# Attention scores in two 64-row passes, two heads to a double bank, and three single banks for the maxima

### What is the reference?

```python
x = x + tanh(g_xattn) * xattn(layernorm(x), ctx, ctx)        # 512 queries, 1601 keys
x = x + tanh(g_ffn) * expert_attn(layernorm(x))              # 512 queries, 512 keys
# in each: q, k, v = projections; per head
attn = softmax(q @ k.T); out = attn @ v; out = out @ Wo.T + bo
```

### What does the change do?

Scores of two heads (rows 0 to 63 and rows 64 to 127) are computed side by side, in two passes that add up in the bank: 64 rows of the leading four products, then 32 rows of the last two products with the 3 rows of the maximum. The two heads lie in the two halves of a double bank, and one exponential takes both. Two double banks serve the scores and ScalarE's other jobs, three single banks VectorE's. A job of the maxima takes two single banks and is reduced by two instructions. Q, K and aT jobs fill a double bank at once, V jobs of the expert stage are cut in three. The host's plan goes by new costs and places.

```diff
-KROWS = [99, 128]
-FILL_DMAS = 6
+FIRST = 4
+HALF_ROWS = [64, 35]
+FILL_DMAS = 8
+PAIR_NS = 960
-        self.tiles = Ring(3, self.plans, ("S", "M", "xT", "aT", "Q", "K", "h", "gb"))
-        self.jobs = Ring(2, self.plans, ("max", "OT", "O", "V", "lg", "W"))
+        self.tiles = Ring(2, self.plans, ("S", "M", "xT", "aT", "Q", "K", "h", "gb"))
+        self.jobs = Ring(3, self.plans, ("max", "OT", "O", "V", "lg", "W"), wide=("max",))
-        ring = [ctx.enter_context(nc.psum_tensor(f"{tag}_ring{i}", [128, 2, 512], F32)) for i in range(2)]
-        tile = [ctx.enter_context(nc.psum_tensor(f"{tag}_tile{i}", [128, 512], F32)) for i in range(3)]
+        tile = [ctx.enter_context(nc.psum_tensor(f"{tag}_tile{i}", [128, 2, 512], F32)) for i in range(2)]
+        ring = [ctx.enter_context(nc.psum_tensor(f"{tag}_ring{i}", [128, 512], F32)) for i in range(3)]
...
-                least = max(loc[op] - ring.depth + 1, loc[after] + 1 if after else -10 ** 9)
+                least = max(loc[op] + ring.size(op) - ring.depth, loc[after] + 1 if after else -10 ** 9)
...
                         for e in range(2):
-                            j, r = 2 * e + hp, 64 * e
-                            mm = pe.matmul(slot[:, 1 - e, i * CW[c]:(i + 1) * CW[c]],
-                                           qst[r:r + 64, g, j, 128 * qt:128 * qt + 128],
-                                           kst[r:r + 64, g, j, 512 * c:512 * c + CW[c]], start=True, stop=True)
+                            r = 64 * e
+                            mm = pe.matmul(ring[jobs.slot(where, op, e)][:, i * CW[c]:(i + 1) * CW[c]],
+                                           qst[r:r + 64, g, hp, 0, 128 * qt:128 * qt + 128],
+                                           kst[r:r + 64, g, hp, 0, 512 * c:512 * c + CW[c]], start=True, stop=True)
+                            if qt == several[-1]:
+                                mm.then_inc(ring_full, 1)
...
-                    rows = KROWS[j // 2]
-                    mm = pe.matmul(bank[0:KR[kt], :], kst[0:rows, g, j, 128 * kt:128 * kt + KR[kt]],
-                                   qst[0:rows, g, j, :], start=True, stop=True)
+                    for half in range(2):
+                        for e in range(2):
+                            r = slice(64 * e, 64 * e + HALF_ROWS[half])
+                            mm = pe.matmul(bank[0:KR[kt], e, :], kst[r, g, hp, half, 128 * kt:128 * kt + KR[kt]],
+                                           qst[r, g, hp, half, :], start=(half == 0), stop=(half == 1))
...
-                    done = act.activation(prob[s % NPROB][0:KR[kt], j, :], bank[0:KR[kt], :], ACT.Exp)
+                    done = act.activation(prob[s % NPROB][0:KR[kt], hp, :, :], bank[0:KR[kt], :, :], ACT.Exp)
...
-                        out, seen = mxp[:, QT * hp + qt, :, c], slot[:, :, 0:CW[c]]
-                    done = dve.tensor_reduce(out, seen, AX.X, ALU.max)
+                    for e in range(2):
+                        dve.wait_ge(ring_full, n + 1 + e)
+                        seen = ring[jobs.slot(where, op, e)]
+                        if qt is not None:
+                            out, seen = mxp[:, QT * hp + qt, e, c:c + 1], seen[:, 0:CW[c]]
...
+                        dve.tensor_reduce(out, seen, AX.X, ALU.max).then_inc(ring_free, 1)
```

More of the change, by code:

```diff
@@ L52, with __init__, size @@
 TERMS = [(0, 0), (0, 1), (1, 0), (1, 1), (0, 2), (2, 0)]
-KROWS = [99, 128]
-FILL_DMAS = 6
+FIRST = 4
+HALF_ROWS = [64, 35]
+FILL_DMAS = 8
 NPROB = 4
+PAIR_NS = 960
+TENSOR_NS = {"V": 1750, "Q": 3430, "O": 1750, "W": 900, "OT": 850, "aT": 1700, "xT": 850, "M": 620}
+VECTOR_NS = {"V": 600, "OT": 1000, "O": 600, "W": 600, "lg": 3000}
 class Ring:
[L64 to L70, removed]
+    def __init__(self, depth, plans, members, wide=()):
+        self.depth, self.wide = depth, wide
+        self.loc, self.total = {}, {}
+        for kind, ops in plans.items():
+            n, places = 0, {}
+            for op in ops:
+                if op[0] in members:
+                    places[op] = n
+                    n += self.size(op)
+            self.loc[kind], self.total[kind] = places, n
+        self.per_iter = self.total["mid"]
+        assert self.per_iter % depth == 0, self.per_iter
+    def size(self, op):
+        return 2 if op[0] in self.wide else 1
     def base(self, b):
-        size = {kind: len(uses) for kind, uses in self.loc.items()}
-        start = size["opening"] + size["prologue"]
+        start = self.total["opening"] + self.total["prologue"]
         if isinstance(b, str):
-            return {"opening": 0, "prologue": size["opening"]}[b] if b != "tail" else self.base(B - 1) + size["last"]
+            if b == "tail":
+                return self.base(B - 1) + self.total["last"]
+            return {"opening": 0, "prologue": self.total["opening"]}[b]
         if isinstance(b, int) and b == 0:
@@ L80, in base @@
         if isinstance(b, int) and b == B - 1:
-            return self.base(B - 2) + size["nearly"]
-        return b * self.per_iter + (start + size["first"] - self.per_iter)
+            return self.base(B - 2) + self.total["nearly"]
+        return b * self.per_iter + (start + self.total["first"] - self.per_iter)
     def uses(self, b):
@@ L183, in place @@
             ops = [op for i in window for op in here[i]] + mx
-            until = n * 2 * T + sum(self.tensor_cost(op) for op in ops)
+            until = n * PAIR_NS + sum(self.tensor_cost(op) for op in ops)
             work = sum(self.vector_cost(op) for op in ops)
@@ L250, in run_stage @@
     LAST_V = ("V", len(st.v_jobs) - 1)
-    LAST_K = {c: [k for k in st.k_tiles if k[1] == c][-1] for c in range(NC)}
+    LAST_XT = st.xT_last
     ctx = ExitStack()
@@ L508, in body @@
                 if ahead:
-                    sp.wait_ge(tile_done, tiles.before(b, ("xT", 1)) + 1)
+                    sp.wait_ge(tile_done, tiles.before(b, LAST_XT) + 1)
                     sp.sem_inc(sp_past, 1)
@@ L563, in job @@
                     pe.wait_ge(fill_done[g], b * (FILL_DMAS * 16) + FILL_DMAS * 16)
-                    for i, qt in enumerate([qt] if qt is not None else range(QT)):
+                    several = [qt] if qt is not None else list(range(QT))
+                    for i, qt in enumerate(several):
                         for e in range(2):
-                            j, r = 2 * e + hp, 64 * e
-                            mm = pe.matmul(slot[:, 1 - e, i * CW[c]:(i + 1) * CW[c]],
-                                           qst[r:r + 64, g, j, 128 * qt:128 * qt + 128],
-                                           kst[r:r + 64, g, j, 512 * c:512 * c + CW[c]], start=True, stop=True)
-                elif kind == "OT":
+                            r = 64 * e
[4 more added lines that the diff above has]
+                                mm.then_inc(ring_full, 1)
+                    return
+                if kind == "OT":
                     pe.wait_ge(heads_copied, b * G + op[1] + 1)
                     for qt in range(QT):
-                        mm = pe.transpose(slot[:, 0, 128 * qt:128 * qt + 128], hsb[:, 128 * qt:128 * qt + 128], ident[:])
+                        mm = pe.transpose(slot[:, 128 * qt:128 * qt + 128], hsb[:, 128 * qt:128 * qt + 128], ident[:])
                 elif kind == "O":
-                    pe.wait_ge(tile_done, tiles.at(where, ("aT", 1)) + 1)
+                    pe.wait_ge(tile_done, tiles.at(where, ("aT",)) + 1)
                     if not cross:
@@ L590, in job @@
                         for c in range(CC):
-                            mm = pe.matmul(slot[0:KR[kt], i // 2, 256 * (i % 2):256 * (i % 2) + 256],
+                            mm = pe.matmul(slot[0:KR[kt], 256 * i:256 * i + 256],
                                            cT[:, c, 128 * kt:128 * kt + KR[kt]], wT["v"][:, c, :],
@@ L597, in job @@
                     pe.sem_inc(pe_past, 1)
-                    mm = pe.matmul(slot[0:1, 0, 0:EX], hid[:], gw2[:], start=True, stop=True)
+                    mm = pe.matmul(slot[0:1, 0:EX], hid[:], gw2[:], start=True, stop=True)
                 elif kind == "W":
@@ L602, in job @@
                     for c in range(CC):
-                        mm = pe.matmul(slot[:, 0, 256 * c:256 * c + 256], vw[:, op[1], 128 * c:128 * c + 128],
+                        mm = pe.matmul(slot[:, 256 * c:256 * c + 256], vw[:, op[1], 128 * c:128 * c + 128],
                                        uc[:, op[1], :], start=True, stop=True)
@@ L624, in tile_use @@
                     for i in range(2 * QT):
-                        mm = pe.transpose(bank[:, 64 * i:64 * i + 64].bitcast(BF16), mparts[:, i, :], identb[:])
+                        mm = pe.transpose(bank[:, 0, 64 * i:64 * i + 64].bitcast(BF16), mparts[:, i, :], identb[:])
                 elif kind in ("xT", "aT"):
@@ L631, in tile_use @@
                         pe.wait_ge(ring_free, jobs.at(where, ("OT", G - 1)) + 1)
-                    src, c = (xt if kind == "xT" else attn), op[1]
```

(64 more changed lines are left out.)

137 lines of the change are left out of this document (70 added, 67 removed).

### What did one profiled run look like?

How to read it: one execution, slowest core, us unless ns; L and a number is a source line. 1 busy time by engine, 2 the same in 40 slices (tenths; PEclk the granted TensorE clock), 3 DMA queues, 4 the chain that set the end, 5 groups by cost and what they waited for, 6 DMA issues and landing times. The chain is left out here.

```text
span 4535.7 us, 79533 instructions
## 1 busy us (share of the span) xinstructions
PE 4106.7 (91%) x23104; PEld 1420.9 (31%) x23104; DVE 3111.7 (69%) x3949; ACT 2887.8 (64%) x5155; POOL 1059.0 (23%) x1435
## 2 busy tenths in 40 slices
PE   4999999999999999999999999997589898898888
PEld 2233232332323333233332323322233333333333
DVE  5777676776766667676676767773567777777775
ACT  1666676666666666666666766676266666665666
POOL 4211213122121211212112131201323333233330
PEclk7999999999999999999999999999699999999999
DMA  5323233232333323333232332310232322323221
GB/s 168 88 77 82 81 88 95 79 78 83 87 92 97 78 82 78 93 91 92 82 78 81 91 89 77 78 43 31 93 96 95 102 92 96 103 92 102 92 93 52
DMA packets 225784, 393.42 MB, mean 87 GB/s; under 512 B 45698, under 2 KB 123010, under 8 KB 225410
## 3 DMA queue, kind: packets, MB, share of 16 engines
q1 hardware_dynamic: 225410, 388.77, 29.8%
HBM read 217.72 MB, written 170.97 MB: 86 GB/s over the span
## 5 line engine op out<-in xcount | busy, mean ns | idle before, releaser
L854 DVE TENSOR_REDUCE cross_mxp<-cross_ring 128x2 f32<-128x1024 f32 (+1 forms) x1664 | 1910.0, 1181 | 693.8 <-PE cross_ring L567 679.0
L728 ACT ACTIVATE cross_prob<-cross_tile 128x512 f32<-128x512 f32 (+1 forms) x3328 | 1791.7, 599 | 785.3 <-PE cross_tile L619 733.2
L619 PE MATMUL cross_tile<-cross_qst,cross_kst 99*128 99x512 bf16 (+3 forms) x3328 | 1102.6, 389 | 47.3 <-ACT cross_qst L743 25.2
L677 PE MATMUL cross_heads<-cross_prob,cross_vp 128*32 128x512 f32 x6656 | 887.9, 605 | 0.1
L728 ACT ACTIVATE expert_prob<-expert_tile 128x512 f32<-128x512 f32 x1024 | 566.5, 599 | 375.5 <-PE expert_tile L619 369.6
L567 PE MATMUL cross_ring<-cross_kst,cross_qst 64*128 64x512 bf16 (+1 forms) x4096 | 625.6, 343 | 122.4 <-DVE cross_mxp L854 71.8
L854 DVE TENSOR_REDUCE expert_mxp<-expert_ring 128x2 f32<-128x1024 f32 x512 | 607.4, 1219 | 142.1 <-PE expert_ring L567 131.9
L619 PEld LDWEIGHTS cross_tile<-cross_qst,cross_kst 99*128 99x128 bf16 (+3 forms) x3328 | 266.8, 98 | 861.8 <-ACT cross_prob L728 515.4
L1023 POOL COPY cross_vp<-cross_vs 128x208 f32<-128x208 f32 x256 | 81.8, 365 | 1762.8 <-DVE cross_vs L870 919.2
L567 PEld LDWEIGHTS cross_ring<-cross_kst,cross_qst 64*128 64x128 bf16 x4096 | 160.8, 93 | 818.5 <-issue 413.7
L619 PE MATMUL expert_tile<-expert_qst,expert_kst 99*128 99x512 bf16 (+1 forms) x1024 | 365.5, 394 | 21.1 <-ACT expert_qst L743 13.2
(11 more groups left out here) (168 smaller groups left out, 3293.9 us busy)
## 6 DMA issues: line engine op xcount, KB each, us to landing
cross_k<-cross_parts SPq DMA_DIRECT2D x288, 256.0 KB
cross_kst<-cross_k SPq DMA_DIRECT2D x64, 600.4 KB, 5.8
cross_cT<-in_ctxT SPq DMA_DIRECT2D x16, 1601.0 KB, 9.4
cross_kst<-cross_k SPq DMA_DIRECT2D x64, 400.2 KB, 6.6
cross_q<-cross_parts SPq DMA_DIRECT2D x96, 256.0 KB
expert_q<-expert_parts SPq DMA_DIRECT2D x96, 256.0 KB
expert_k<-expert_parts SPq DMA_DIRECT2D x96, 256.0 KB
cross_kst<-cross_k SPq DMA_DIRECT2D x64, 200.1 KB, 7.5
```

The costliest lines, as they stand in the source:

```text
L619: mm = pe.matmul(bank[0:KR[kt], :], kst[0:rows, g, j, 128 * kt:128 * kt + KR[kt]], qst[0:rows, g, j, :], start=True, stop=True)
L677: mm = pe.matmul(heads[32 * j:32 * j + 32, :], vp[g % 2][0:KR[kt], kt, VW * j:VW * j + 32], prob[s % NPROB][0:KR[kt], j, :], start=(kt == ...
L728: done = act.activation(prob[s % NPROB][0:KR[kt], j, :], bank[0:KR[kt], :], ACT.Exp)
L854: done = dve.tensor_reduce(out, seen, AX.X, ALU.max)
```

### What were the times without the change?

| | value |
|---|---|
| time, median | 4530.72 us |
| span of the profiled execution | 4535.7 us, granted TensorE clock 0.968 |
| PE (TensorE matmul) busy | 4106.7 us, 91% |
| PEld (weight load) busy | 1420.9 us, 31% |
| DVE (VectorE) busy | 3111.7 us, 69% |
| ACT (ScalarE) busy | 2887.8 us, 64% |
| POOL (GpSimd) busy | 1059.0 us, 23% |
| L854 reductions: cross of 1024 columns and rest; expert | 1910.0 us and 607.4 us busy |
| L728 exponentials: cross; expert | 1791.7 us and 566.5 us busy |

### What did the forecast say?

The prediction took TensorE to bound the kernel, before and after: 4530 us less 320 us for saved tiling changes plus 80 us for the smaller ring is 4290 us, faster by 5%, range 4180 to 4430 us.

### Faster or slower?

Change in run time: +11.5%.

The changed kernel takes 5055.19 us (5051.61 to 5058.78, 2 runs) against 4530.72 us: ratio 1.115, 95% interval 1.112 to 1.118. It is slower by 11%.

The account below looks back on a forecast made before the run.

Parts of the forecast that it names:

- TensorE bounds the kernel and loses about 0.10 us at each change of tiling: TensorE, busy for 91% of the span, loses about 0.10 us whenever its matmuls change tiling, and stays the bound.
- 2.8 changes are saved per key tile, 320 us: Scores and maxima share the 64-row tiling: 2.8 changes saved x 0.105 us x 1,088 key tiles is 320 us.
- halving the reductions adds 370 us to VectorE: About 160 ns of each reduction is fixed; halving all 2,304 takes VectorE from 3112 to 3480 us, 83% of 4210.
- the smaller ring gives back 80 us: Maxima jobs need two of three single banks, so TensorE runs ahead by one bank and waits more: 80 us given back.
- the lock-step of TensorE and VectorE: Three single banks cost TensorE another 0.16 us per job over 2,304 jobs: 370 us, time 4660 us; slower given 0.07.
- the single exponential shortens ScalarE: One exponential of 1024 columns shortens ScalarE, which waits for TensorE anyway; no time was credited.

### Why was the prediction wrong?

It forecast 4290 us with a range to 4430 us, faster by 5%; measured were 5055 us, slower by 11%. The main cause of the loss: in the change TensorE waits for a bank ahead of the maxima's matmuls for 730 us, where it was 220 us. A job of the maxima takes two of three single banks, so the next one can start only about 1.17 us after it, when the first of its reductions is done, and the change's plan puts half of the jobs closer than that. The banks alone, put into the kernel before, made it 5.4% slower (4780 us); two reductions per job in place of one, without the other banks, made 0.4% (4553 us). Order alone, in the changed kernel with its three banks kept (exactly one job of the maxima per pair of scores, the second of a key tile behind its scores), brought it from 5055 to 4705 us, all of it in the cross stage: 3489 to 3094 us, against 3174 us before. So a better order takes 350 us away; the plan of before was not run with the changed scores, so how much of the loss the change's plan made against that one is not measured.

Point by point:

- **That TensorE bounds the kernel and loses about 0.10 us at each change of tiling** held for the loss at a change; after the change TensorE was busy for 80% of the span and waited. Scores follow the maxima at 0.22 us, where it was 0.32 us. The Trainium skill, in TensorEngine Tiling (Array Packing), Key Properties, says that a change of the tiling mode drains TensorE; the trace agrees, with 0.10 us each.
- **That 2.8 changes are saved per key tile, 320 us,** was about right in the count and too high in what came. Counted over the two traces, the changes go from 5,601 to 2,788, 2,813 fewer or 2.6 per key tile, which is 295 us at 0.105 us each. With the reductions cut to 64 columns in both kernels, TensorE is busy 165 us less after the change (3876.7 against 4041.2 us). Stretches at 1.2 GHz hide a part: TensorE is busy in them for 174 us after and 97 us before, and with half of that as the price of the slow clock the estimate is about 200 us saved. What ate the other 90 us or so was not looked into.
- **That halving the reductions adds 370 us to VectorE** was mis-sized: VectorE is busy 91 us more. There are 2,176 jobs of the maxima and not 2,304, and the fixed part of 160 ns, taken from the lengths of reductions of two widths, is mostly hidden: a reduction starts before the one ahead of it has ended. From start to start it is 0.60 us for 512 columns and 1.14 us for 1024, so a job costs VectorE 0.06 us more and not 0.16 us.
- **That the smaller ring gives back 80 us** is the step that failed: TensorE's idle time ahead of the maxima grew by 510 us, 0.23 us a job. The prediction saw that TensorE would run ahead by one bank, and even named the lock-step of TensorE and VectorE as the strongest other way, but it looked at VectorE's average load of 83% and gave the lock-step 0.16 us a job. What the ring asks for is a distance: 0.39 us of matmuls, 0.69 us of reduction and 0.09 us between, which has to fit between one job and the next in TensorE's order. Only 0.66 us of work stood there inside a key tile, and 0.22 us behind a projection. With the reduction cut to 64 columns, 0.22 us, the distance was 0.70 us, and TensorE still waited 275 us, at 31% load of VectorE. Behind a projection, where the change's plan has up to four jobs in a row, VectorE also works without a pause, two reductions in 1.20 us: there its pace would hold back the third and fourth job in a larger ring too. The Trainium skill, in TensorEngine Tiling (Array Packing), PSUM Bottleneck, warns that tiling speeds up TensorE and not the emptying of its banks; here, outside such rows of jobs, the rate of emptying sufficed and the number of banks did not: with the jobs spread evenly the cross stage took 3094 us with the same reductions.
- **That the single exponential shortens ScalarE** held: 1023 ns for 1024 columns against twice 599. Its two double banks are not free, though: with one job of the maxima per pair of scores, TensorE waits 111 us in the expert stage ahead of scores, mostly (78.6 us) for a bank from which ScalarE still copies maxima.
- **The clock** was not in the prediction. The granted clock fell from 0.968 to 0.939. TensorE was busy at 1.2 GHz for 195 us before and 476 us after; with half of that as its price the slower clock cost about 141 us more, by this estimate. So the 521 us are 564 us of idle time, about 141 us of slower clock, and about 184 us saved. Idle time alone does not bring the clock down: with only the three single banks in the kernel before TensorE was idle for 649 us, 220 us more than before, and the clock was 0.973.

What stays open: the expert stage. It lost 205 us (1362 to 1568 us), its idle time ahead of the maxima's matmuls grew by 156 us, and neither order tried brought it back. With the reductions cut to 64 columns in both kernels the cross stages are equal (3070 and 3068 us), and the expert stage is still 133 us longer after the change. In the kernel before with only three single banks it lost no more than 34 us. Whether its other places in the plan, its two double banks or its lower clock (0.94 before, 0.91 after, 0.87 with one job per pair of scores) make the rest was not told apart. A version with scores in 64-row passes and two double banks for VectorE was not tried: with two double banks for the scores and one for the heads' sums it would need nine banks, where the Trainium skill, in PSUM — Partial Sum Buffer, section PSUM: the matmul accumulator, counts eight; both kernels here use eight.

### What carries over to other kernels?

Price a smaller ring of banks by a distance and not by load: the longest stretch from a job's first matmul to the release of its first bank must fit between neighbours in the producer's order where the ring holds no second job, or the producer waits each time, even where the consumer's average load is low. Where two jobs stand close, put a long group of instructions between them: the same jobs, moved so that the heads' product or the scores stand between them, took 350 us less. And when saved time does not arrive, compare idle time per releaser before and after: here TensorE's busy time fell, and the idle time ahead of one group of matmuls held 510 of the 564 us that were added.

### What did the runs show of the hardware?

- The granted clock fell to 1.2 GHz without a long pause: behind one projection TensorE issued four pairs of matmuls 1.17 to 1.20 us apart, the first three 0.39 us long, and from the fourth on, at 2302.74 us, everything took nearly twice as long (0.61 for 0.39 us, 1.93 for 1.06 us). The Trainium skill, in TensorE: Matmul & The Clock Gate, section A second HAM failure mode: psum-queue depth-cycling, tells of short pauses between groups of matmuls that make the clock swing; these rows agree. It does not fall every time: the four pairs from 2324.60 us on, of the same form, stayed at 2.4 GHz. Of the 48 such rows of four in the changed kernel, 31 had a fall between their first pair and 3 us behind their last. In the cross stage the clock fell 52 times in the changed kernel, 51 times with the second job of a key tile moved and these rows kept, 21 times with the jobs spread out, and 16 times in the kernel before.
- The same idle time went with different clocks in the expert stage: the granted clock was 0.91 in the change and 0.87 with one job of the maxima per pair of scores, with TensorE idle for 380 and 375 us.
- Two reductions of 512 columns cost VectorE little more than one of 1024, 1.20 against 1.14 us from start to start; in a row each one starts about 0.08 us before the one ahead has ended. Put into the kernel before, 2,176 times, they took it from 4534 to 4553 us.
